# A decoder layer's experts on TensorE: the loop body of a tile begins one piece later, and the register reads move ahead of the turns of the gated rows

### What is the reference?

```python
x = layernorm(x + lightning_attention(x))      # 1024 rows of 256, 16 heads of 128
x = layernorm(x + cross_attention(x, ctx_512))
x = layernorm(x + moe(x))

def moe(x):                                    # 8 experts, the best 2 of each row
    combine = top-2 softmax weights of x @ Wg.T
    for e in range(8):                         # INTER = 704
        h = silu(x @ w1[e].T) * (x @ w3[e].T)
        out = out + combine[:, e:e+1] * (h @ w2[e].T)
```

### What does the change do?

The hidden products become a function of their own and are called at the end of a stage for the next tile, behind the turns of the gated rows. The two register reads for the next tile stand ahead of these turns, and the read for the output product stands first in the stage. The order of the matmuls on TensorE is the same; the place at which the loop jumps back, and the places of the register reads, are other ones. Other engines are not touched.

```diff
+            def hidden(i, par, weights):
+                loads, at = weights
+                pe.wait_ge(s_tT, i + 1)
+                pe.wait_ge(s_ew, loads)
+                for c in range(2):
+                    if later(i, 1):
+                        pe.wait_ge(s_hm[c], i)
+                    for g in range(2):
...
+                    ins.then_inc(s_h[c], 1)
+
             def expert_stage(i, par, h, t, y):
                 nxt = 1 - par
-                if h:
-                    loads, at = weights_of(i) if later(i, 1) else first_weights
-                    pe.wait_ge(s_tT, i + 1)
-                    pe.wait_ge(s_ew, loads)
-                    for c in range(2):
...
-                        ins.then_inc(s_h[c], 1)
+                if y:
+                    at1 = pe.value_load(one(place, i - 1), min_val=0, max_val=SLOTS - 1)
                 if t:
                     pe.wait_ge(s_xt[nxt], 8 * (i + 3) if par else 8 * (i + 2))
                     if later(i, 0):
                         pe.wait_ge(s_tT, i + 1)
                     turn(ps_x1, lambda k: xt_rows[nxt][:, k * P:(k + 1) * P], s_tt)
                 if y:
-                    at1 = pe.value_load(one(place, i - 1), min_val=0, max_val=SLOTS - 1)
                     for b in range(2):
                         pe.wait_ge(s_hT[b], i)
...
                     ins.then_inc(s_yd, 1)
+                if t:
+                    weights = weights_of(i + 1) if later(i, 0) else first_weights
                 if h:
...
                     ins.then_inc(s_ht, 1)
+                if t:
+                    hidden(i + 1, nxt, weights)
```

More of the change, by code:

```diff
@@ L1457, in _ @@
             first_weights = weights_of(0)
+            def hidden(i, par, weights):
[6 more added lines that the diff above has]
+                    for g in range(2):
+                        passes = [(x, w, k) for x, w in ((xt_h, w_l), (xt_l, w_h), (xt_h, w_h)) for k in range(KT)]
+                        for n, (x, w, k) in enumerate(passes):
+                            col = k * 2 * INTER + g * INTER + c * HB
+                            ins = mm(sc_all[:, 2 * c + g, 0:HB], x[par][:, k, :],
+                                     w[:, bass.ds(at, 1), col:col + HB].rearrange("p a n -> p (a n)"),
+                                     start=(n == 0), stop=(n == len(passes) - 1))
+                    ins.then_inc(s_h[c], 1)
             def expert_stage(i, par, h, t, y):
                 nxt = 1 - par
-                if h:
-                    loads, at = weights_of(i) if later(i, 1) else first_weights
-                    pe.wait_ge(s_tT, i + 1)
-                    pe.wait_ge(s_ew, loads)
-                    for c in range(2):
[L1466 to L1474, removed]
-                        ins.then_inc(s_h[c], 1)
+                if y:
+                    at1 = pe.value_load(one(place, i - 1), min_val=0, max_val=SLOTS - 1)
                 if t:
```

### Where does the old version spend its time?

How to read it: one execution, slowest core, us unless ns; L and a number is a source line. 1 busy time by engine, 2 the same in 40 slices (tenths; PEclk the granted TensorE clock), 3 DMA queues, 4 the chain that set the end, 5 groups by cost and what they waited for, 6 DMA issues and landing times.

```text
span 575.9 us, 11647 instructions
## 1 busy us (share of the span) xinstructions
PE 517.7 (90%) x4024; PEld 461.5 (80%) x4025; DVE 316.6 (55%) x622; ACT 224.9 (39%) x405; POOL 111.0 (19%) x159
## 2 busy tenths in 40 slices
PE   7999997999899999999979798987899999999920
PEld 7889886888798887988868577775899999999920
DVE  5374671774937648467464687646243333333346
ACT  4454543453544545455442564511222222222200
POOL 2010210110202102021022445661000000000164
PEclk9999997999999999999988999997899999999985
DMA  6437599787979989979791888111019585981133
GB/s 217 178 110 223 201 321 335 230 282 210 302 228 370 372 299 295 375 269 369 246 361 49 311 307 328 41 62 55 10 38 347 180 327 222 346 336 47 42 104 123
DMA packets 61052, 130.57 MB, mean 227 GB/s; under 512 B 11488, under 2 KB 35680, under 8 KB 61024
## 3 DMA queue, kind: packets, MB, share of 16 engines
q1 hardware_dynamic: 53440, 120.62, 60.4%
q10 hardware_dynamic: 6048, 5.38, 2.8%
q0 software_dynamic: 1536, 4.20, 2.3%
HBM read 72.92 MB, written 53.00 MB: 219 GB/s over the span
## 4 chain that ended last, share of the span: by engine, by line
PE 63%; DMA 12%; DVE 10%; issue 6%; SPq 3%; ACT 3%; POOL 1%; DVEq 0%; POOLq 0%; ACTq 0%
PE ps_qkgv L1223 16%; PE ps_qkgv L1472 10%; PE ps_y L1275 8%; PE ps_qkgv L1235 7%; PE ps_y L1491 5%; DMA wf_raw<-in_wf 4%; DMA w_l<-wf_lo 4%; PE ps_o L1260 4%; DVE wf_l L913 2%; DMA w_h<-wf_hi 2%; PE ps_s L1249 2%; SPq L453 2%; PE ps_y L1360 2%; PE ps_y L1207 1%; PE ps_y L1392 1%
## 5 line engine op out<-in xcount | busy, mean ns | idle before, releaser
L705 POOL TENSOR_TENSOR sq_acc<-sq_acc,o_sq 128x512 f32<-128x512 f32 x30 | 44.8, 1492 | 229.9 <-ACT o_sq L525 219.8
L1223 PE MATMUL ps_qkgv<-xh,w_l 128*128 128x512 f32 x192 | 66.3, 426 | 0.0
L1223 PE MATMUL ps_qkgv<-xh,w_h 128*128 128x512 f32 x192 | 59.6, 392 | 1.3 <-ACT w_h L487 1.3
L1223 PE MATMUL ps_qkgv<-xl,w_h 128*128 128x512 f32 x192 | 60.2, 395 | 0.0
L913 DVE TENSOR_TENSOR wf_l<-wf_raw,wf_h 128x1162 fp32r<-128x1162 f32 x30 | 55.1, 1837 | 0.0
L866 DVE SCALAR_TENSOR_TENSOR go<-tg,ps_o 128x512 f32<-128x512 f32 x32 | 22.0, 688 | 56.4 <-issue 32.5
L538 ACT ACTIVATE wf_h<-wf_raw 128x1162 fp32r<-128x1162 f32 x30 | 35.3, 1176 | 33.0 <-DMA wf_raw<-in_wf 32.8
L1158 DVE TENSOR_TENSOR hid<-act_h,ps_qkgv 128x352 f32<-128x352 f32 x40 | 20.9, 521 | 47.5 <-ACT act_h L643 47.5
L1472 PE MATMUL ps_qkgv<-w_l,xt_h 128*128 x160 | 41.5, 341 | 5.7 <-DVE xt_l L1162 2.2
L883 DVE TENSOR_TENSOR acc<-acc,ps_y 128x512 f32<-128x512 f32 x32 | 21.9, 688 | 44.1 <-PE ps_y L1275 44.1
L1223 PEld LDWEIGHTS ps_qkgv<-xh,w_h 128*128 128x128 f32 x192 | 36.1, 188 | 9.7 <-ACT w_h L487 1.5
(11 more groups left out here) (221 smaller groups left out, 1123.8 us busy)
## 6 DMA issues: line engine op xcount, KB each, us to landing
wf_raw<-in_wf SPq DMA_DIRECT2D x30, 581.0 KB, 6.0
wf_hi<-wf_h SPq DMA_DIRECT2D x30, 581.0 KB, 7.4
wf_lo<-wf_l SPq DMA_DIRECT2D x30, 581.0 KB, 3.5
w_h<-wf_hi SPq DMA_DIRECT2D x32, 544.0 KB, 5.7
w_l<-wf_lo SPq DMA_DIRECT2D x32, 544.0 KB, 9.1
x_sorted<-zero SPq DMA_DIRECT2D x8, 1024.0 KB, 8.0
w_raw<-in_wa SPq DMA_DIRECT2D x16, 384.0 KB, 6.7
y_sorted<-zero SPq DMA_DIRECT2D x3, 1024.0 KB, 9.0
```

The source lines that it names most:

```text
L705: nc.gpsimd.tensor_tensor(half, half, o_sq[s % 2][:, :], ALU.add).then_inc(s_sqa, 1)
L1223: ins = mm(bank[:, :], w[:, k, which, :], x[:, k, toks], start=(i == 0), stop=(i == len(passes) - 1))
```

### How fast was the old version?

| what | value |
|---|---|
| median of 3 runs | 576.67 us (576.56 to 577.96) |
| the profiled execution's own time | 577.62 us |
| its span in the trace | 575.9 us |
| TensorE (PE) busy | 517.7 us, 90% of the span |
| VectorE (DVE) busy | 316.6 us, 55% |
| ScalarE (ACT) busy | 224.9 us, 39% |
| hidden products, tile by tile | 3 x 160 matmuls, 41.5, 39.5 and 39.3 us |

### What did the forecast say?

The prediction took TensorE as nearly unbroken and the experts' weight loads as owning much of the chain. A gain of 0.4 us less 0.3 us returned left 0.1 to 0.2 us, forecasting 576.4 us, range 575.4 to 577.6.

### Faster or slower?

The kernel now needs 1.3% less time.

The kernel after takes 570.62 us (median of 4 runs, 567.23 to 570.72), beside 577.32 us for the kernel before on the same chip: a ratio of 0.9872, 95% interval 0.9832 to 0.9911.

The account below looks back on a forecast made before the run.

Parts of the forecast that it names:

- all the change can remove is TensorE's idle time put down to issue, 2.2 us: Expert stage, ahead of the hidden matmuls: only this idle time, 2.2 us in six places, can go.
- the 0.22 us pause of the weight loads between two tiles without a jump: Between two tiles inside the loop body: only the weight loads pause, 0.22 us, and the matmuls not at all.
- the weights own the chain from 453 to 498 us: From 453.09 to 497.83 us the chain goes through the next experts' weight loads; a faster TensorE only waits longer.
- more of the jump is covered behind the hidden products: At the loop's jump: 24 longer matmuls should cover more of it than six short turns; matmuls stopped 0.35 to 0.37 us.
- What I let come back for the jump behind the hidden products: At 439.57, 483.20 and 497.83 us the moved jump might show 0.1 us each time, giving back 0.3 us.
- the 0.88 us of idle time that I had counted on the chain: TensorE's own stretches, before 424.88 and at 511.99, 526.58 and 533.97 us: 0.88 us idle, half taken as gain, 0.4 us.
- a net gain of 0.1 to 0.2 us: Whole kernel: 0.4 us gained less 0.3 us given back at the jumps, about 0.1 to 0.2 us less.

### Why was the prediction wrong?

**The cause.** The gain comes from the place of the two register reads of a tile. Ahead of the turns of the gated rows TensorE's sequencer waits for VectorE. In the old kernel the reads stood behind this wait: they began when the rows were written (459.3 us in one tile) and kept the sequencer until 460.93, and the hidden products' first weight load came at 461.17, where the weight loads of the turns had ended at 460.95. Now they begin 0.9 us before the rows are written, under the output product. With this one edit to the old kernel, the jump left where it was, the kernel took 570.85 us beside 577.77 us for the old one, and the expert stretch 127.65 us, as with the whole change. With the whole change but the reads put back behind the turns it took 575.2 us, beside 577.98 us for the old one.

**The step that all the change can remove is TensorE's idle time put down to issue, 2.2 us: wrong.** This step failed most. I had the 0.22 us pause of the weight loads between two tiles without a jump in hand, and dropped it since the matmuls showed no idle time. But the delayed weight loads delay the matmuls: hidden products that took 3.85 us in the kernel after took 4.04 to 4.18 us in most tiles before, the time being counted as busy. Of the 7.5 us that the stretch lost, 3.3 us were matmul idle time ahead of the hidden products (2.2 put down to issue, 1.1 to weights), and 4.2 us, the rest, lay in such pieces. The weight loads show it in one row: idle for 7.2 us in 17 places ahead of the hidden products before, and not once after. On how close a kernel is to roofline, the Trainium skill says in Perfetto Trace Analysis (the note under its title): "matmul busy time (the `TensorMatrix` row) is a bad metric, because matmuls are pipelined", and sends the reader to the busy share of the weight loads, and to the share of the peak matmul rate. The runs agree that the matmuls' busy time hides a loss: with the reads put back, the matmuls were 20.00 us busy in a stretch of 20 us, as in the kernel after, while the weight loads were busy 19.50 instead of 19.93 us.

**The step that the weights own the chain from 453 to 498 us, so that a faster TensorE only waits longer: wrong.** TensorE was faster in just that stretch and waited for no weights. The semaphore that the hidden products wait for counts the landings for all experts. A slot set free is filled for the expert three further on, while the next tile has had its weights for long; a landing of those later weights near the end of a gap was taken for what ended the gap. The gap that ended at 483.20 us is a case: the loads that landed then were begun at 468.56, and SyncE begins an expert's loads only when all those of the expert before have landed, here at 467.99. The output product behind this gap (487.53 to 489.70) set a finished expert's slot free, so the tile at 483.20 was the first of the next expert, whose weights had been in since 467.99. The 0.8 and 0.3 us put down to weights were gaps at jumps, and they went with the rest. I should have asked which expert the load belonged to before I followed the chain through it.

**The step that more of the jump is covered behind the hidden products: right, but not the point.** With the jump moved and the reads put back behind the turns, the gaps at the jumps went and the stretch lost 3.7 us, half of the gain. With the reads moved and the jump left in its old place, the whole gain was there (569.87 and 570.85 us). The jump cost time only because it and the reads followed one another on the sequencer after the same wait: at one jump of the old kernel the wait ended at 451.85, the jump came at 452.0, the reads from 452.4 to 453.8, and the weight load at 454.08 us. What I let come back for the jump behind the hidden products, 0.1 us at three of them, did not show: a tile takes 6.88 us there as elsewhere.

**The term that was missing.** I priced the gaps, and never the sequencer's work. The trace before had it: two loads of 0.30 us with their register operations, about 1.6 us in a row and 0.24 us more to the first weight load, after a wait for a semaphore that left only 1.7 us from the rows being written (459.23) to the end of the turns' weight loads (460.95). The Trainium skill, Advanced Engine Details and Errata, Sequencer Loop, has control instructions executed by the sequencer itself while engine instructions go to a queue. The reads here agree: 0.30 us each on the sequencer, hidden when they began 0.9 us before the rows were written, and not when they came behind the wait for them.

**The range.** 575.4 to 577.6 us could not hold 570.6, since its lower end allowed little more than the 0.88 us of idle time that I had counted on the chain. That count was itself short: it left out the longest gap, 0.68 us at 410.10, which stands on the same chain and went with the change. And a net gain of 0.1 to 0.2 us from 576.67 gives 576.5, not the 576.4 us forecast, which decides nothing.

### What carries over to other kernels?

Put register reads, and other work that an engine's sequencer does itself, ahead of the semaphore wait that holds it, and not behind; with two reads just behind that wait the kernel took 579.67 us here, just ahead of it 570.62 us. Look at the weight loads' gaps as well as at those of the matmuls: a matmul stream that is busy without a break can still be 0.2 us late per tile. And before following a chain through a transfer, check that the transfer belongs to the data that the waiting instruction needs, above all where one semaphore counts the landings of many.

### What did the runs show that was not expected?

A part of the gain was given back at the end. The last output product, behind a pause of 2.4 us in both kernels, took 2.53 us before and 4.01 us after. In the kernel after (the busy times by stretch: its length, busy PE, PEld, DVE, ACT, POOL, granted clock, DMA share, GB/s; then the chain):

```profile
537.00:542.50 5.50, 3.16 (x27) 2.92 (x25) 1.97 (x4) 1.34 (x3) 3.98 (x6) 1.00 0.43 122
542.50:546.70 4.20, 3.99 (x18) 3.68 (x18) 0.11 (x1) 0.00 (x0) 2.76 (x3) 0.59 0.35 100
```

```profile
542.56 4.01 PE ps_y L1495 x18
```

In the kernel before:

```profile
550.00:553.20 3.20, 2.51 (x18) 2.30 (x18) 0.43 (x2) 0.00 (x0) 2.35 (x3) 1.00 0.37 109
```

The granted clock was 1.00, the level of 2.4 GHz, up to 542.5 us, and 0.59 in the mean of the stretch behind, so mostly at 1.2 GHz; in the kernel before it was 1.00 in the stretch from 550 to 553.2 us. The kernel with the jump put back (3.94 us), that with the reads put back (3.90 us) and that with the reads' place alone (4.00 us) showed the slow product; the one with the reads behind the wait had 2.53 us as before. So the four kernels whose matmuls had no idle time between the tiles from 410 us on had it, and the two with idle time did not, each in one profile; why was not tried.

The jump back of the loop has its own price on TensorE's sequencer. Its compare and branch, in the kernel before (ns least, median, most):

```profile
L312 PEldq COMPARE_BRANCH  x7: 76/207/235, 437.3 to 524.8; - x7
```

The Trainium skill, Advanced Engine Details and Errata, Control Flow Timing, gives about 108 ns for it; here the median is 207 ns on TensorE, and 50 and 56 ns on ScalarE and VectorE in the same loop, and the measurement decides. With the reads early, the jump's time cost the kernel nothing all the same.
